# Routing in smaller steps between the maxima, and the maxima's DMAs on ScalarE's queue

## The chip, the cores and the metric

One NeuronCore of a Trainium2 chip. TensorE (PE; its weight loads are shown apart as PEld), VectorE (DVE), ScalarE (ACT) and GpSimd (POOL) compute; SyncE (SP) only issues DMAs. The metric is the device time of one execution in microseconds (us).

## The reference

A batch of 8 sequences of 512 tokens with 256 features passes four residual blocks: attention a (causal, with ALiBi), a mixture of experts, attention b (its scores are multiplied by a decay), and the same mixture again. Cut to what matters:

```python
x = x + attention_a(layernorm(x))     # 16 heads of 16, softmax(q k / 4 + alibi, causal)
x = x + experts(layernorm(x))
x = x + attention_b(layernorm(x))     # softmax(q k * exp(-0.01 |i - j|) / 16)
x = x + experts(layernorm(x))

def experts(x):
    scores = sigmoid(x @ gate.T)                      # 32 experts
    sfc = scores + bias
    keep the 4 best of 8 groups (by the group's max of sfc), and in them the 6 best experts
    tw = scores of the 6, over their sum, * 2.5
    return sum over the 6 of tw * expert(x)  +  shared_expert(x)
```

## The kernel before

`attention()` runs twice, as stage a (`decayed` false) and stage b (`decayed` true); after each, `experts()` runs the routed experts over rows that the stage has scattered to DRAM. Within a stage, engine programs are written by hand and meet at semaphores. The order on each engine is the order in which the code is written.

A stage runs eight rounds, one for each batch n. Round n has four groups g of four heads, and each group has ND steps d (4 in stage a, 8 in stage b). QUARTER = ND / 4, so (g, quarter) names sixteen places of a round. In each step PE makes the scores of group g (`scores`), and the first-pass scores of a group two ahead (`pass1`), whose row maxima VectorE takes (`maximum`, L1157); the first-pass tiles go through a ring of three PSUM banks (`rbank`), in which every later product of the round must also take its bank. ACT takes the exponentials (`exps`), and PE multiplies by v (`weigh`).

The maxima of a group are used as extra rows of the query stack: PE turns them (`transpose_max`), ACT and VectorE split them into a high and a low half (`split_max`; tile `mhl`), and `load_max` stores these to DRAM (L515) and loads them back as rows of the stack (L520). Both are DMAs of SP. They stand in SP's program between the other transfers of the round: the loads of the stacks (`load_stack`, L503 and L506), the stores of the next batch's q and k halves (`store_halves`, L490), `load_x` and `keep_x`. SP waits for `ml_ready` before the store, and for `m_out` (the store has landed) before the loads; what stands behind in its program waits too.

`stages(g, d, ...)` is the table of what else happens at a place: the projections of batch n+1 ("xT", "q", "k", "v"), the output of attention of batch n-1 ("onT", "y"), and the routing of batch n-1: "rln" and "rscale" (layer norm; GpSimd's `route_roots`, L649, stands between them), "rxT", "rlog" (logits), "rchoose" 0 to 2 and "rplace" (the 6 of 32), "rrank", and the shared expert "rup", "rdown". "ln" and "scale" with 2 are the layer norm of batch n+2. VectorE does a place's part after the step's maxima, after `split_max` and after `copy_o`.

GpSimd in a round of stage b: `place_v` (v of the last group), then in turns `collect` (7 DMAs that bring batch n+2 of x and add to it the six expert rows per token, each waiting for the one before) and `scatter` (24 indirect DMAs, L656, that send the routed rows of batch n-2), then `route_roots(n-1)`, then `roots(n+2)`. `collect` of batch n+2 begins only when `keep_x(n+1)` has stored the tile that it overwrites; `keep_x(1)` stands at the end of SP's round 0.

After round 7 the list `end` routes batch 7 with nothing beside it. There GpSimd sends all 24 scatters of batch 6, then runs `route_roots(7)`; VectorE's `route_scale` waits for both, because batch 7's rows go to the tile `xr` from which the scatters of batch 6 read (semaphore `sent`). Then come the logits, the choice, the ranks (`idx`), and 24 scatters of batch 7. SP meanwhile loads the expert weights into `w_exp` (L597, L599) and, when VectorE knows how many rows each expert has, writes 32 blocks of padding (L609).

## Time and profile before

| | us |
|---|---|
| median of 3 runs | 2999.21 (2998.9 to 3015.24) |
| the profiled execution | 3009.85 |
| its span in the trace | 3008.2 |

The chain that ended last, as the page gives it, reaches back only over the last 80 us (the final sums), so the waits have to be read stage by stage. In the profiled execution stage a's rounds lie between 66 and 812 us, its end up to 926, stage b's rounds between 1388 and 2457, its end up to 2558; the experts and the final sums fill the rest.

### The profile page before, as it was taken

The page shows a single profiled execution, that of the slowest core. Times are in us where ns is not written, and L with a number is a line of the kernel's source. Part 1 is how long each engine was busy: PE and PEld are TensorE (multiplying, and loading weights), DVE is VectorE, ACT ScalarE, POOL GpSimd, SP SyncE. Part 2 cuts the span into 40 slices and gives each one's busy share as a digit, 9 for nine tenths or more (in the row PEclk, how much of TensorE's full clock was granted, in tenths as well). Part 3 has the DMA queues.
Part 4 walks back from the last instruction along what each step waited for, and adds up shares of the span by engine and source line. Part 5 has one row for each costly group of instructions (what it writes and reads, how often), then busy time and mean ns, then how long its engine had stood idle before and what let it go on. Part 6 is the DMA issues. An engine that isn't in the chain of part 4 may idle for free. (4 is left out here: it accounts for less than half of the span.)

```text
span 3008.2 us, 54323 instructions
## 1 busy us (share of the span) xinstructions
PE 2388.0 (79%) x15044; PEld 1628.4 (54%) x15045; DVE 1615.6 (54%) x5714; ACT 1202.9 (40%) x2439; POOL 927.8 (31%) x985
## 2 busy tenths in 40 slices
PE   4998888899837999827659888888789972899980
PEld 2555454455517999813324445444445541899970
DVE  4665555566524666535335555555456632566657
ACT  2333223233305666622324444343345530566650
POOL 0003303321444666610011314040403333466650
PEclk7998879889858999956869899897889996999995
DMA  5435424533485666575546556464646337666659
GB/s 152 109 91 152 129 70 135 150 104 98 134 282 181 192 187 188 163 195 117 111 88 125 159 118 177 98 180 87 171 90 175 113 132 243 223 192 187 191 165 371
DMA packets 294495, 467.98 MB, mean 156 GB/s; under 512 B 36168, under 2 KB 196056, under 8 KB 294312
## 3 DMA queue, kind: packets, MB, share of 16 engines
q1 hardware_dynamic: 226976, 314.42, 38.1%
q0 software_dynamic: 63120, 147.38, 16.9%
q10 hardware_dynamic: 4224, 4.19, 0.4%
q8 instruction: 67, 1.10, 0.2%
q14 instruction: 108, 0.88, 0.1%
HBM read 263.23 MB, written 202.72 MB: 155 GB/s over the span
## 5 line engine op out<-in xcount | busy, mean ns | idle before, releaser
L1015 ACT ACTIVATE pt_b<-s_b,sfac_b 128x512 f32<-128x512 f32 (+3 forms) x512 | 381.4, 791 | 431.8 <-PE s_b L764 428.8
L1537 POOL DMA_INDIRECT ys<-ey,eplace x448 | 432.3, 965 | 323.1 <-issue 186.9
L1157 DVE CUSTOM_DVE_ANT_0 r_b<-r_b,dwin_b 128x512 f32<-128x512 f32 x512 | 343.2, 716 | 277.5 <-PE r_b L741 267.1
L1568 PEld LDWEIGHTS ebg<-exT,ewup 128*128 128x128 f32 x3584 | 472.5, 193 | 31.6 <-DVE ewup L1639 6.7
L1568 PE MATMUL ebg<-exT,ewup 128*128 128x128 f32 x3584 | 477.3, 276 | 3.2 <-DVE ehT L1646 3.0
L1639 DVE COPY ewup<-w_exp 128x512 f32 x448 | 191.8, 428 | 322.7 <-PE ebg L1568 229.7
L761 PE MATMUL s_b<-stacks 104*128 104x128 f32 (+3 forms) x1024 | 295.5, 384 | 41.2 <-DMA stacks<-m 26.6
L741 PE MATMUL r_b<-stacks 96*128 96x512 f32 x512 | 209.7, 490 | 134.0 <-DVE mcol_b L1157 73.2
L1157 DVE CUSTOM_DVE_ANT_0 r_a<-r_a,cwin_a 128x128 f32<-128x128 f32 (+3 forms) x512 | 240.2, 515 | 129.4 <-PE r_a L741 110.5
L1015 ACT ACTIVATE pt_a<-s_a 128x1024 f32<-128x1024 f32 (+3 forms) x256 | 170.6, 702 | 282.5 <-PE s_a L764 281.7
L761 PEld LDWEIGHTS s_b<-stacks 104*128 104x128 f32 x1024 | 166.2, 204 | 196.2 <-issue 134.5
L1576 PE MATMUL eby<-w_exp,ehT 128*128 x896 | 268.6, 382 | 1.1 <-ACT ey L1613 1.1
L741 PE MATMUL r_a<-stacks 96*128 96x128 f32 (+3 forms) x512 | 173.0, 424 | 93.9 <-DVE mcol_a L1157 51.8
L1613 ACT ACTIVATE ey<-eby,ext 128x256 f32<-128x256 f32 x448 | 212.3, 474 | 83.6 <-PE eby L1576 74.8
L1559 PE MATMUL ebx<-ident,ext 128*128 128x128 f32 x896 | 173.1, 275 | 72.6 <-DMA ext<-xs 72.6
L656 POOL DMA_INDIRECT xs<-xr_b,idx_b x192 | 188.1, 979 | 135.3 <-DVE idx_b L1289 70.2
L656 POOL DMA_INDIRECT xs<-xr_a,idx_a x192 | 185.5, 966 | 131.1 <-issue 69.0
L780 PE MATMUL o_b<-pt_b,v_b 128*32 128x512 f32 (+3 forms) x2048 | 209.9, 484 | 1.4 <-ACT pt_b L1015 1.2
L1604 ACT COPY exT<-ebx 128x256 f32<-128x256 f32 x448 | 167.0, 373 | 72.5 <-PE ebx L1559 72.1
L1608 ACT ACTIVATE eth<-ebg 128x128 f32<-128x128 f32 x448 | 124.4, 278 | 147.8 <-PE ebg L1568 145.8
L741 PEld LDWEIGHTS r_b<-stacks 96*128 96x128 f32 x512 | 89.7, 212 | 153.0 <-DVE mcol_b L1157 87.6
L741 PEld LDWEIGHTS r_a<-stacks 96*128 96x128 f32 x512 | 93.4, 219 | 134.6 <-DVE mcol_a L1157 85.8
(292 smaller groups left out, 3426.0 us busy)
## 6 DMA issues: line engine op xcount, KB each, us to landing
stacks<-qk SPq DMA_DIRECT2D x320, 256.0 KB, 5.4
ext<-xs SPq DMA_DIRECT2D x448, 160.0 KB
w_exp<-ys SPq DMA_DIRECT2D x8, 3072.0 KB
xl_b<-ys POOLq DMA_DIRECT2D x42, 512.0 KB, 10.3
w_exp<-in_gu SPq DMA_DIRECT2D x4, 4096.0 KB, 27.4
qk<-hi_b SPq DMA_DIRECT2D x64, 256.0 KB
qk<-hi_a SPq DMA_DIRECT2D x48, 256.0 KB
qk<-lo_b SPq DMA_DIRECT2D x48, 256.0 KB
```

The costliest lines, as they stand in the source:

```text
L656: nc.gpsimd.indirect_dma_start(xs_dram, bass.IndirectOffsetOnAxis(ap=idx[:, i, k:k + 1], axis=0), xr[:, i, :], None).then_inc(sent, 16)
L741: nc.tensor.matmul(bank[:, 0:cols], qst[0][g][0:96, h, qb * P:(qb + 1) * P], kst[g][0:96, h, 0:cols], start=True, stop=True).then_inc(p1_m ...
L761: nc.tensor.matmul(sbank[pair][:, hh, q0:q1], kst[g][:, h, kb * P:(kb + 1) * P], qst[f][g][:, h, q0:q1], start=True, stop=False)
L780: mm = nc.tensor.matmul(obank[32 * h:32 * h + 32, q0:q1], v[:, kb, at:at + 32], pt[d % 2][h // 2][:, h % 2, q0:q1], start=d == 0, stop=d = ...
L1015: nc.scalar.activation(pt[d % 2][pair][:, :, q0:q1], sbank[pair][:, :, q0:q1], ACT.Exp, scale=sfac[:, f, kb:kb + 1] if decayed else 1.0).t ...
L1157: nc.vector.tensor_tensor_reduce(out=bank[:, 0:cols], in0=bank[:, 0:cols], in1=other, scale=1.0, scalar=LOW, op0=ALU.mult if decayed else ...
L1537: nc.gpsimd.indirect_dma_start(ys_dram, bass.IndirectOffsetOnAxis(ap=at, axis=0), y[q % NB][:], None).then_inc(y_out[q % NB], 16)
L1559: mm = nc.tensor.transpose(bx[q % 2][:, c, :], xt[q % NX][:, c * P:(c + 1) * P], ident[:])
L1568: mm = nc.tensor.matmul(bg[q % 2][:, half, :], wup[q % 2][:, (2 * c + half) * FI:(2 * c + half + 1) * FI], xT[q % 2][:, c, :], start=c == ...
L1576: nc.tensor.matmul(by[q % 2][:, :], hT[q % NH][:], w_exp[:, bass.ds(w + DC * 2 * FI, D)], start=True, stop=True).then_inc(y_mm, 1)
L1613: nc.scalar.activation(y[q % NB][:], by[q % 2][:], ACT.Copy, scale=xt[q % NX][:, bass.ds(column, 1)]).then_inc(y_ready, 1)
L1639: nc.vector.tensor_copy(wup[q % 2][:], w_exp[:, bass.ds(w, DC * 2 * FI)]).then_inc(wup_ready, 1)
```

## The change

Three things change.

`load_max` is split into `store_max` and `load_max`, both issued by ACT: the store after the exponentials of step d = QUARTER, the loads after those of step d = 2 QUARTER. ACT now waits for `ml_ready`, `m_in` and `m_out`. SP loses 64 stores and 96 loads, and `keep_x(1)` moves to the front of its round 0 in stage b.

VectorE's routing is cut into twelve steps ("rln" 0 and 1, "rscale" 0 and 1, "rchoose" 0 to 5, "rplace" 0 to 2 in two places), and the layer norm of batch n+2 into four ("stats", "aggr", "norm" 0 and 1). A new table `quiet` sets them directly behind two maxima, ahead of `split_max` and `copy_o`; the layer norm of batch n+2 comes earlier than before in stage b ((2, 2) and (3, 0) instead of (3, 0) and (3, 2)), and `roots(n+2)` on GpSimd with it. In stage b "rup" 1 goes from (2, 3) to (3, 2).

The last batch's rows get a buffer of their own, `xr_last`, laid over `pt`, which is free by then; `route_scale` of the last batch no longer waits for `sent` (the wait moves to just ahead of the write of `idx`), and `route_roots(B - 1)` stands between the 12th and the 13th of the 24 scatters.

```diff
+    def quiet(g, quarter, half, first, more):
+        at = (g, quarter, half)
+        routed = {
+            (1, 3 if decayed else 2, 0): [("rln", 0)], (1, 3 if decayed else 2, 1): [("rln", 1)],
+            (2, 0, 0): [("rscale", 0)], (2, 0, 1): [("rscale", 1)],
+            (2, 3, 0): [("rchoose", 0)], (2, 3, 1): [("rchoose", 1)],
+            (3, 0, 0): [("rchoose", 2)], (3, 0, 1): [("rchoose", 3)],
+            (3, 1, 0): [("rchoose", 4)], (3, 1, 1): [("rchoose", 5)],
+            (3, 2, 0): [("rplace", 0)], (3, 2, 1): [("rplace", 1), ("rplace", 2)],
+        }.get(at, [])
+        ahead = {
+            (2, 2, 0): [("stats", 2)], (2, 2, 1): [("aggr", 2)],
+            (3, 0, 0): [("norm", 0)], (3, 0, 1): [("norm", 1)],
+        } if decayed else {
+            (1, 3, 0): [("stats", 2)], (1, 3, 1): [("aggr", 2)],
+            (2, 1, 0): [("norm", 0)], (2, 1, 1): [("norm", 1)],
+        }
+        return routed * (not first) + ahead.get(at, []) * more
...
+        xr_last = weights[:, 1].rearrange("p j a l -> p (j a l)")[:, 0:TB * XW].rearrange("p (t x) -> p t x", t=TB)
...
             def round_(n, first, second, more, last):
-                load_max(n, 1)
+                if first and owed is not None:
+                    keep_x(1)
...
-                if first and owed is not None:
-                    keep_x(1)
...
             for i in range(TB):
+                if i == TB // 2:
+                    route_roots(B - 1)
                 scatter(B - 2, i, 0, TOPK)
-            route_roots(B - 1)
...
+            def store_max(n, r):
+                k = G * n + r
+                wait_alone(act, ml_ready, k + 1)
+                wait_alone(act, m_in, 16 * NMI * k)
+                act.dma_start(m_rows.rearrange("k (f r) t -> k f r t", r=2),
+                              mhl[:].bitcast(F32).unsqueeze(1).broadcast_to([HG * TB, forms, 2, P])).then_inc(m_out, 16)
+            def load_max(n, r):
+                wait_alone(act, m_out, 16 * (G * n + r + 1))
+                for f in range(forms):
+                    row = 96 + 4 * f
+                    act.dma_start(qst[f][r % G][row:row + 2 * forms, :, :].bitcast(F32),
+                                  m_rows.rearrange("(h q) r t -> r h q t", q=TB)).then_inc(m_in, 16)
...
                         exps(n, g, d)
                         if moves_max(g, d, last):
                             split_max(ring, n, g + 1)
+                        if d == QUARTER and moves_max(g, 0, last):
+                            store_max(n, g + 1)
+                        if d == 2 * QUARTER and moves_max(g, 0, last):
+                            load_max(n, g + 1)
...
+                if part == 0:
+                    dve.wait_ge(rrstd_ready, m + 1)
+                    if not isinstance(m, int) or m < B - 1:
+                        wait(dve, sent, 16 * TB * TOPK * m)
...
-                        for r, i in tiles(g, d, last):
-                            maximum(ring, n, r, i)
+                        some = tiles(g, d, last)
+                        for part in range(2 // QUARTER):
+                            for r, i in some[part * 2:part * 2 + 2]:
+                                maximum(ring, n, r, i)
+                            for name, r in quiet(g, d // QUARTER, d % QUARTER + part, first, more):
+                                stage(ring, n, name, r)
```

SyncE's program at the start of round 0 of stage b, from the last stack load of the prologue. Before:

```order
L503 DMA stacks<-qk 32x4x512 x2
L506 DMA stacks<-qk 32x4x512
L515 DMA m<-mhl_b 32x1x256
L520 DMA stacks<-m 4x16x128 x2
L515 DMA m<-mhl_b 32x1x256
L520 DMA stacks<-m 4x16x128 x2
L490 DMA qk<-hi_b 8x16x512
```

The same place after:

```order
L523 DMA stacks<-qk 32x4x512 x2
L526 DMA stacks<-qk 32x4x512
L541 DMA x_mid<-xl_b 128x4x256
L510 DMA qk<-hi_b 8x16x512
```

The stores and loads of the maxima (`m`) are gone, and the store of `keep_x(1)` (`x_mid<-xl_b`) stands ahead of the halves of batch 1.

ScalarE's program in the second group (g = 1) of that round, from the exponentials of its first step. After:

```order
L1034 ACTIVATE pt_b<-s_b,sfac_b 128x1024 x4
L1011 ACTIVATE mhl_b<-r_b 16x128
L996 ACTIVATE hi_b<-r_b 128x512 x2
L1034 ACTIVATE pt_b<-s_b,sfac_b 128x2x128 x2
L1034 ACTIVATE pt_b<-s_b,sfac_b 128x2x384 x2
L1018 DMA m<-mhl_b 32x1x256
L1034 ACTIVATE pt_b<-s_b,sfac_b 128x2x256 x4
L1026 DMA stacks<-m 4x16x128 x2
```

Before, the rows are the same without the two DMA rows. The store stands behind step 2 of 8, the loads behind step 4.

VectorE's program in the loop's round of stage b, at the first two steps of the third group (g = 2); `ISA r_b,mcol_b` is a maximum. Before:

```order
L1157 ISA r_b,mcol_b<-r_b,dwin_b 128x512
L1157 ISA mcol_b 128x1
L1168 SCALAR_TENSOR_TENSOR mhl_b<-r_b,mhl_b 16x128
L1173 REGISTER_ALU
L1174 COPY oT_b<-o_b 128x512
L57 REGISTER_ALU
L1211 TENSOR_SCALAR xr_b<-xa_b,rmv_b,rrstd_b 128x256 x4
```

The same place after:

```order
L1186 ISA r_b,mcol_b<-r_b,dwin_b 128x512
L1186 ISA mcol_b 128x1
L57 REGISTER_ALU
L1244 TENSOR_SCALAR xr_b<-xa_b,rmv_b,rrstd_b 128x256 x2
L1197 SCALAR_TENSOR_TENSOR mhl_b<-r_b,mhl_b 16x128
L1202 REGISTER_ALU
L1203 COPY oT_b<-o_b 128x512
```

Half of `route_scale`, with its wait for GpSimd's `rrstd`, now stands ahead of `split_max` and `copy_o`; the other half follows the next step's maxima.

## Rows read from the trace of the kernel before

**Rows 1.** Busy time by engine in one stretch: PE, PEld, DVE, ACT, POOL; then PE's clock
```profile
265.00:365.00 100.00, 81.37 (x422) 47.97 (x421) 54.26 (x216) 27.68 (x46) 22.16 (x26) 0.85 0.41 108
```

**Rows 2.** Waits of VectorE, whole span: us in total, times, longest
```profile
DVE stats_b L1102 <- DMA xl_b<-ys: 56.7, 1, 56.7
...
DVE stats_a L1102 <- DMA xl_a<-in_x: 23.9, 4, 7.3
...
DVE xr_b L1211 <- POOL rrstd_b L649: 3.4, 3, 1.8
```

**Rows 3.** Waits of PE in stage b's rounds 1 to 7
```profile
PE r_b L741 <- DVE mcol_b L1157: 73.2, 11, 56.6
PE r_b L741 <- DMA stacks<-qk: 29.3, 5, 8.2
PE s_b L761 <- DMA stacks<-m: 20.2, 3, 10.3
PE s_b L761 <- ACT pt_b L1015: 13.3, 10, 6.0
```

**Rows 4.** Waits of PE in stage a's rounds 1 to 7
```profile
PE r_a L741 <- DVE mcol_a L1157: 46.9, 64, 3.6
PE r_a L741 <- DMA stacks<-qk: 22.6, 5, 6.6
```

**Rows 5.** Waits of SP's queue, whole span: the loads of the maxima for their store
```profile
SPq L520 <- DMA m<-mhl_b: 104.7, 32, 16.1
...
SPq L520 <- DMA m<-mhl_a: 94.2, 32, 12.6
```

**Rows 6.** Timeline, round 0 of stage b: start, length, what, idle before
```profile
1387.26 1.22 PE L761 MATMUL s_b<-stacks 104*128 104x512 f32 x2 [6.42 <-DMA stacks<-m]
...
1480.93 52.19 SPq L534 DMA_DIRECT2D x_mid<-xl_b  x2
...
1489.58 0.82 POOL L641 DMA_DIRECT2D xl_b<-x_mid  x1 [93.97 <-DMA x_mid<-xl_b]
...
1535.58 0.80 PE L741 MATMUL r_b<-stacks 96*128 96x512 f32 x1 [56.64 <-DVE mcol_b L1157]
```

**Rows 7.** Timeline, end of stage a: GpSimd, VectorE and SP's queue
```profile
811.18 1.04 POOL L656 DMA_INDIRECT xs<-xr_a,idx_a  x1 [31.37 <-DVE idx_a L1289]
...
825.68 0.42 DVE L1204 TENSOR_SCALAR rve_a<-rmv_a 128x4 f32<-128x4 f32 x1
...
841.35 1.04 POOL L649 TENSOR_TENSOR rrstd_a<-rve_a,mhalf_a 128x4 f32<-128x4 f32 x1
...
846.07 1.38 DVE L1211 TENSOR_SCALAR xr_a<-xa_a,rmv_a,rrstd_a 128x256 f32<-128x256 f32 x4 [19.96 <-DMA xs<-xr_a,idx_a]
...
863.76 1.81 SPq L605 DMA_DIRECT2D xs<-pt_a  x4
...
872.15 0.18 DVE L1289 TENSOR_SCALAR idx_a<-slot_a 128x24 uint32<-128x24 f32 x1
...
881.99 23.89 SPq L609 DMA_DIRECT2D xs<-pt_a  x32
```

**Rows 8.** Timeline, end of stage b: the same
```profile
2451.26 1.04 POOL L656 DMA_INDIRECT xs<-xr_b,idx_b  x1 [40.60 <-DVE idx_b L1289]
...
2470.62 0.17 DVE L1204 TENSOR_SCALAR rve_b<-rmv_b 128x4 f32<-128x4 f32 x1
...
2486.20 1.38 DVE L1211 TENSOR_SCALAR xr_b<-xa_b,rmv_b,rrstd_b 128x256 f32<-128x256 f32 x4 [15.41 <-DMA xs<-xr_b,idx_b]
...
2505.62 1.81 SPq L605 DMA_DIRECT2D xs<-pt_b  x4
...
2520.79 23.62 SPq L609 DMA_DIRECT2D xs<-pt_b  x32
```

**Rows 9.** Timeline, round 3 of stage b, start of the third group
```profile
1901.41 1.58 POOL L649 TENSOR_TENSOR rrstd_b<-rve_b,mhalf_b 128x4 f32<-128x4 f32 x1
...
1903.11 1.45 DVE L1211 TENSOR_SCALAR xr_b<-xa_b,rmv_b,rrstd_b 128x256 f32<-128x256 f32 x4 [0.98 <-POOL rrstd_b L649]
```

More of the change, by code:

```diff
@@ L175, in stages @@
             (1, 2): ([("y", 0)], [], []),
-            (1, 3): ([("rln", 0)], [], [("v", 0)]),
-            (2, 0): ([("rscale", 0)], [], []),
+            (1, 3): ([], [], [("v", 0)]),
             (2, 1): ([("rxT", 0)], [("oT", 1)], []),
             (2, 2): ([("rlog", 0), ("rup", 0)], [], []),
-            (2, 3): ([("rchoose", 0), ("rup", 1)], [], []),
-            (3, 0): ([("rchoose", 1)], [], [("ln", 2)] * more),
-            (3, 1): ([("rchoose", 2)], [("oT", 2)], []),
-            (3, 2): ([("rplace", 0)], [], [("scale", 2)] * more),
+            (3, 1): ([], [("oT", 2)], []),
+            (3, 2): ([("rup", 1)], [], []),
             (3, 3): ([("rrank", 0), ("rdown", 0)], [], []),
@@ L238, in attention @@
                   + [("p1", 4, i) for i in range(HG * TB)] + [("mT", 4)] + [("p1", 5, i) for i in range(HG * TB)])
-    end = [("oT", -1), ("onT", 0), ("y", 0), ("rln", 0), ("rscale", 0), ("rxT", 0), ("rlog", 0), ("rup", 0), ("rchoose", 0),
-           ("rchoose", 1), ("rchoose", 2), ("rplace", 0), ("rrank", 0), ("rup", 1), ("rdown", 0)]
+    end = [("oT", -1), ("onT", 0), ("y", 0), ("rln", 0), ("rln", 1), ("rscale", 0), ("rscale", 1), ("rxT", 0),
+           ("rlog", 0), ("rup", 0), *[("rchoose", r) for r in range(6)], *[("rplace", r) for r in range(3)],
+           ("rrank", 0), ("rup", 1), ("rdown", 0)]
     plan_end = [k for stage, r in end for k in banks_of(stage, r)] + [("tables", 0), ("tables", 1)]
@@ L272, in attention @@
         v = sb("v", [P, TB, H * (HD + 1) + 32 - (HD + 1)])
-        pt = [[sb(f"pt{i}{j}", [P, 2, L]) for j in range(2)] for i in range(2)]
+        weights = sb("pt", [P, 2, 2, 2, L])
+        pt = [[weights[:, i, j] for j in range(2)] for i in range(2)]
         oT = sb("oT", [P, L])
@@ L508, in load_stack @@
                                  ).then_inc(st_ready[g], 16)
-            def load_max(n, r):
-                k, g = G * n + r, r % G
-                wait_alone(sp, ml_ready, k + 1)
-                wait(sp, m_in, 16 * NMI * k)
-                sp.dma_start(m_rows.rearrange("k (f r) t -> k f r t", r=2),
-                             mhl[:].bitcast(F32).unsqueeze(1).broadcast_to([HG * TB, forms, 2, P])).then_inc(m_out, 16)
-                sp.wait_ge(m_out, 16 * (k + 1))
-                for f in range(forms):
-                    row = 96 + 4 * f
-                    sp.dma_start(qst[f][g][row:row + 2 * forms, :, :].bitcast(F32),
-                                 m_rows.rearrange("(h q) r t -> r h q t", q=TB)).then_inc(m_in, 16)
             def load_x(n):
@@ L675, in round_ @@
                 for g in range(1, G):
-                    if more and g == (G - 1 if decayed else 1):
+                    if more and g == (2 if decayed else 1):
                         roots(n + 2)
@@ L1250, in choose @@
                     at(nc.vector.tensor_scalar_add(biased, biased, 0.0))
-                else:
+                elif part == 4:
                     for i in range(TB):
@@ L1255, in choose @@
                     at(nc.vector.tensor_copy(topr[:, :, 0:TOPK], top[:, :, 0:TOPK]))
+                else:
                     for i in range(TB):
@@ L1342, in stage @@
                 if name == "ln":
-                    variances(n + r)
+                    variances(n + r, 0)
+                    variances(n + r, 1)
                 elif name == "scale":
-                    scale(n + r)
+                    scale(n + r, 0)
+                    scale(n + r, 1)
+                elif name == "stats":
+                    variances(n + r, 0)
+                elif name == "aggr":
+                    variances(n + r, 1)
+                elif name == "norm":
+                    scale(n + 2, r)
                 elif name == "xT":
@@ L1360, in stage @@
                 elif name == "rplace":
-                    place(n - 1)
+                    place(n - 1, r)
                 elif name == "rup":
```

144 lines of the change are left out of this document (76 added, 68 removed).

## The prediction

> **What bounds the kernel now.** I read three views: the windows, to see which engine is full in a stage; the waits of each engine, to see what ends its idle time; and the timeline at the places that the waits name. The windows show PE as the fullest engine of a round (81.4 of 100 us in stage a's loop), VectorE at 54 and ACT at 28, and PE's mean clock at 0.85 of full speed [rows 1]. So a round is PE's work plus PE's waits, and what fills an engine other than PE costs nothing until PE waits for it. The waits of PE in rounds 1 to 7 have few sources: VectorE's maxima, which free the three banks of the ring (73.2 us in stage b, 46.9 in stage a), the stacks from DRAM (29.3 and 22.6), and in stage b the rows of the maxima (20.2) and ACT (13.3) [rows 3, 4]. Of the 73.2, one wait of 56.6 is not of this kind: VectorE itself waits there for batch 2 of x [rows 2, 6]. Outside the rounds the end of each stage is a chain: scatters of batch 6, GpSimd's root, VectorE's scale, the choice, `idx`, the scatters of batch 7, with VectorE idle for 19.96 and 15.41 us in it [rows 7, 8]. Times below are differences within the profiled execution (3009.85 us, 10.6 above the median); I take their sum off the median, 2999.2.
>
> **The change part by part.**
>
> Round 0 of stage b. `keep_x(1)` is issued only at 1480.93, behind everything else of SP's round, and GpSimd has stood 93.97 us at its first `collect` of batch 2, since 1395.6 [rows 6]. From 1489.58 the seven transfers go out one by one, VectorE waits 56.7 us for them [rows 2], and PE with it for 56.64, until 1535.58 [rows 6]. After, the store leaves as soon as batch 1 is collected. GpSimd had all of batch 1 behind it at 1395.6, and between the store's issue and its release lay 8.7 us (1480.93 to 1489.58), so the seven transfers can start between 1396 and 1405 and, at the pace of the rows (46.0 us from the first one to PE's going on), be over by about 1450. VectorE asks for them now at (2, 2), half a group (16 us) earlier in the round than before (PE's wait began at 1478.9), so about 1463. The wait goes: -55, with bounds of -45 (halves of batch 1 stored beside them slow the transfers) and -58. What is late next there is nothing that I can see.
>
> Start of stage b. PE's first scores wait 6.42 us for the first maxima, whose store stood behind sixteen stack loads [rows 6]. From ACT's queue: between 0 and -6.4; -5, since a store with nothing ahead is a matter of the mean of rows 5 (below), not of 6.
>
> End of stage a. 24 scatters take 841.35 - 811.18 = 30.2 us, 1.26 each, so the 12th is out at 826.3; VectorE's variance is ready at 825.68 + 0.42 = 826.1. With the root (1.04) between the scatters, the scale can start at 827.6 instead of 846.07: -18.5 [rows 7]. Two things could hold it. The write of `idx` now waits for batch 6's scatters: they end one root later, at 842.4, and land 4.7 later (846.07 - 841.35), at 847.1, while `idx` comes at 872.15 - 18.5 = 853.7; this holds nothing. And SP's 32 blocks of padding, 23.89 us of issue, start when VectorE has the counts (881.99), but not before SP is done with the rows ahead, 863.76 + 1.81 = 865.6: at most -16.4. I take -16, from -10 (the scatters of batch 7 meet these blocks earlier and slow each other) to -18.
>
> End of stage b. Here the 12th scatter is out at 2451.26 + 15.1 = 2466.4, but the variance only at 2470.8, so GpSimd stands for 4.4 us, the scale starts at 2472.0 instead of 2486.20: -14.2; SP's bound is 2520.79 - 2507.43 = 13.4 [rows 8]. -13, from -8 to -14.
>
> Stage a, batch n+2 of x. SP issues `load_x` behind the store and load of the maxima, and the load waits for the store: up to 12.6 us [rows 5]. VectorE waits four times, 23.9 us, for that x [rows 2], and PE 22.6 for the stack queued behind it [rows 4]. After, SP issues both right behind the halves. They still stand in SP's queue behind those halves, so they don't land as early as they are issued; and VectorE asks half a step earlier. Between 0 and -22.6; I take half a wait of 6 us in each of four rounds, -12.
>
> VectorE's steps. The longest waits in rows 4 (3.6) lie at the loop's end behind "rrank" and "rdown", which stay whole; four of them leave 46.9 - 14.4 = 32.5 us to the other 60. In stage b, 73.2 - 56.6 = 16.6 [rows 3]. A step after two maxima instead of a whole stage keeps the ring moving, but instructions and semaphore steps stay the same in number. Between 0 and -49; I take half of stage a's, -16, and two thirds of stage b's, whose waits follow the stages that are cut most ("rchoose", "rplace", with the layer norm beside them), -11.
>
> Stage b, third group. The maxima (20.2) and the stacks (29.3) [rows 3] come earlier, but what is late next stands ready: in round 3 GpSimd reaches `route_roots` at 1901.41, behind its seven collections, and VectorE's scale follows at 1903.11, after 0.98 us of waiting [rows 9], 3.4 in three rounds in all [rows 2]. GpSimd's work is not touched, so the rounds with collections can't pass this point sooner, while half of the scale, with that wait, now stands ahead of `split_max` and `copy_o`. Between -49.5 and +10 (2 us in each of five rounds); -6.
>
> ACT's queue. ACT now issues 64 stores and 96 loads, and waits three times a group. ACT is the idlest of the three compute engines in rows 1, and PE waits for it 13.3 us in stage b [rows 3]: 0 if the gaps cover it, +13 if that wait doubles; +5.
>
> The waits that the loads have for their store average 104.7 / 32 = 3.3 and 94.2 / 32 = 2.9 us, with 16.1 and 12.6 as the longest, where the halves stand ahead in SP's queue [rows 5]. I take it that a queue without these halves ahead of it gets the mean or less. The Trainium skill, page "DMA: Bandwidth & Descriptors", section "Issuing engines are not separate DMA queues", speaks against this: DMAs of SP, ACT and GpSimd run on the same 16 engines and interleave, and issuing from several saves only issue time. The same page, section "Queues, rings and completion order", has each DMA engine take turns between the queues by packets, which would let a short store pass a long queue. No row of this trace has two of these queues with a short store on one, so I give the first reading a case of its own.
>
> Sum: -55 - 5 - 16 - 13 - 12 - 16 - 11 - 6 + 5 = -129, so **2870 us**.
>
> **Rivals.**
>
> 1. The store gains nothing by its queue. Where the halves are under way (the second group of each round) it lands after 12.6 us as now, but on ACT, which waits for it a quarter of a group later: a group of stage a is 746 / 32 = 23.3 us, a quarter 5.8, so ACT and its exponentials stand 6.8 us in six rounds, +41; in stage b GpSimd's chain covers the like. The start of stage b gives nothing (+5). 2916. This is where the first section of the Trainium skill's page leads. For it: the same 16 engines carry all. Against: the averages of rows 5 lie far below their longest waits, on the same engines, so order in the queue matters.
>
> 2. New waits on VectorE in stage b. The scale ahead of `split_max` costs the 10 above and the 6 is not gained; the statistics of batch n+2, a quarter and more earlier, meet collections that end some 10 us after GpSimd's last issue, with 8 us in each of four rounds: +32. 2918. For it: 1901.41 in rows 9 lies at the end of that chain. Against: (2, 2) comes half a group (16 us) after that row.
>
> 3. Slower: every store on ACT's queue lands as late as the longest. 12.6 - 5.8 in stage a, 16.1 - 7.9 in stage b (a group there is 31.6 us without the long wait), for 31 groups each: +465, so 3335. It decides from 2.1 us of ACT's standing per group (129 / 62), that is from landings of 8 to 10 us on average. Against: averages of 2.9 and 3.3.
>
> 4. More than forecast: all of rows 3 and 4 that I halved goes too, another 75 us, as PE also keeps its clock: 2795.
>
> **How the numbers follow.** The forecast has 0.66, with 2825 to 2912 as its own range; the first rival 0.11, the second 0.13, the third 0.02, the fourth 0.05; 0.03 is left for a change that doesn't do its work (the long wait of round 0 stays in another place, and with it half of the rest), near 2970. The range of 8 in 10 takes the ends of the large unknowns (steps, stage b's third group) and most of the first two rivals: 2815 to 2922. A measurement of this kernel can tell about 1% (30 us) from no change: faster 0.94, within 0.03, slower 0.03.
>
> **What would show it.** No VectorE wait for `xl_b<-ys` in round 0 of stage b; the scale 18 and 14 us nearer to the first scatter at the two ends, and the last padding blocks 16 and 13 us earlier; the waits of PE for VectorE's maxima halved; the wait of VectorE for `rrstd` in stage b grown to several us in each of five rounds; ACT's loads of the maxima waiting 3 us or less for their store. Wrong would be: ACT standing at `m_out` for over 5 us in most groups, or VectorE at "stats" in stage b.

## The result and the profile after

| | before | after |
|---|---|---|
| median, us | 2999.06 (2987.98 to 3015.24, 4 runs) | 2913.75 (2911.18 to 2928.08, 4 runs) |
| the profiled execution | 3009.85 | 2914.67 |

The ratio is 0.9721, with a 95% interval from 0.9667 to 0.9776: faster by 85 us, inside the range, where 129 had been forecast. To see where the 95.2 us between the two profiled executions lie, I cut both traces at the same work: VectorE's copy of a group's outputs (`copy_o`), which occurs four times a round, and GpSimd's first scatters. For stage a after, rounds 1 to 7 lie between these two rows of VectorE's timeline (start, length, what, idle before):

```profile
141.61 0.69 DVE L1203 COPY oT_a<-o_a 128x512 f32<-128x512 f32 x1 [1.00 <-PE o_a L783]
...
827.35 0.69 DVE L1203 COPY oT_a<-o_a 128x512 f32<-128x512 f32 x1
```

which is 685.7 us. The same two copies stood at 142.02 and 811.49 before: 669.5. All the parts, cut that way:

| us | before | after | difference | forecast |
|---|---|---|---|---|
| up to round 1 of stage a | 142.0 | 141.6 | -0.4 | |
| stage a, rounds 1 to 7 | 669.5 | 685.7 | **+16.3** | -28, and part of ACT's +5 |
| end of a, to batch 7's first scatter | 61.6 | 42.3 | -19.3 | -16 with the next row |
| from there to the first expert's rows | 53.7 | 56.7 | +3.0 | |
| experts, start of stage b | 501.9 | 503.0 | +1.1 | -5 |
| stage b, round 0 | 133.2 | 76.9 | **-56.3** | -55 |
| stage b, rounds 1 to 7 | 895.4 | 869.3 | -26.1 | -17, and part of ACT's +5 |
| end of b, to batch 7's first scatter | 54.8 | 40.8 | -14.0 | -13 with the next row |
| from there to the first expert's rows | 54.1 | 55.6 | +1.5 | |
| the rest | 442.0 | 441.1 | -0.9 | |

So three of four places came out near the size worked out (stage b's rounds 1 to 7 only in part for the reason given, as shown below), and stage a's rounds went the other way, by 44 us or so.

**Round 0 of stage b.** The timeline, SyncE's queue, GpSimd and VectorE, in answer to [rows 6]:

```profile
1383.13 0.41 SPq L541 DMA_DIRECT2D x_mid<-xl_b  x1
...
1401.79 1.29 POOL L646 DMA_DIRECT2D xl_b<-ys  x1 [4.28 <-DMA xl_b<-x_mid]
...
1452.72 1.28 POOL L646 DMA_DIRECT2D xl_b<-ys  x1 [5.13 <-DMA xl_b<-ys]
...
1471.69 1.40 DVE L1128 BATCH_NORM_STATS2 stats_b<-xl_b 128x6 f32<-128x256 f32 x4
```

The store leaves 98 us earlier, the last of the transfers is issued at 1452.72, and VectorE finds batch 2 there (no idle time in the last row). The wait of 56.7 us in [rows 2] has no successor.

**The waits of TensorE in stage a's rounds 1 to 7** (us in total, times, longest), in answer to [rows 4]:

```profile
PE r_a L744 <- DVE mcol_a L1186: 37.2, 84, 3.6
PE r_a L732 <- DVE mcol_a L1186: 22.9, 4, 7.2
PE r_a L744 <- DVE mhl_a L1197: 4.8, 11, 0.5
PE r_a L744 <- DVE on_a L1212: 4.4, 4, 1.1
PE r_a L744 <- DMA stacks<-qk: 4.3, 1, 4.3
```

The wait for the stacks has gone from 22.6 us to 4.3 and the one for maxima from 46.9 to 37.2. But the second row is new: L732 is the projection of v at (1, 3), and it waits four times, 5.7 us each, for maxima. What VectorE is doing then is seen in its waits over the whole span, in answer to [rows 2], and in the timeline of one of the four places:

```profile
DVE stats_a L1128 <- DMA xl_a<-in_x: 24.6, 4, 7.3
DVE xr_b L1244 <- POOL rrstd_b L651: 10.0, 5, 3.5
```

```profile
369.63 2.19 SPq L510 DMA_DIRECT2D qk<-hi_a  x1
...
372.09 2.23 SPq L533 DMA_DIRECT2D xl_a<-in_x  x1
...
380.82 1.99 PE L732 MATMUL r_a<-wv_a,xT_a 128*128 128x256 f32 x8
...
386.98 1.40 DVE L1128 BATCH_NORM_STATS2 stats_a<-xl_a 128x6 f32<-128x256 f32 x4 [6.22 <-DMA xl_a<-in_x]
...
388.96 3.78 PE L732 MATMUL r_a<-wv_a,xT_a 128*128 128x256 f32 x8 [6.15 <-DVE mcol_a L1186]
```

VectorE stands 6.22 us for x with two maxima of the quarter still behind it, TensorE cannot get a bank back and stands 6.15 us in the middle of the projection. The load had been issued at 372.09, right behind the last of the halves' stores (369.63), and was there 14.9 us later. In the same place of the trace before, these are the rows:

```profile
379.84 0.42 SPq L526 DMA_DIRECT2D xl_a<-in_x  x1
...
384.50 1.41 DVE L1102 BATCH_NORM_STATS2 stats_a<-xl_a 128x6 f32<-128x256 f32 x4 [5.31 <-DMA xl_a<-in_x]
```

Issued at 379.84, it was there 4.7 us later. The load leaves 7.75 us earlier and lands 2.5 later; counted from the start of its round, which began 3.5 us later, it leaves 11.2 us earlier and lands one earlier. It now takes its place behind the halves' transfers, where before it left only when the maxima's store behind them had landed.

TensorE's own work also takes longer there: eight of the projection's matmuls take 1.99 us ahead of that wait and eight 3.78 behind it. The window behind the wait, after (columns as in [rows 1], the granted clock is the third figure from the end):

```profile
388.00:391.00 3.00, 2.04 (x5) 1.68 (x6) 1.96 (x11) 0.00 (x0) 0.92 (x1) 0.50 1.08 211
```

The granted clock stands at 0.50, 1.2 in place of 2.4 GHz. Before, it was at 0.50 in this window too, behind a wait of 4.38 us for the stacks, but there the slow work was first-pass tiles and not the projection. From the groups by line of stage a's rounds 1 to 7 (busy us, mean ns of one, idle before), after and before:

```profile
L732 PE MATMUL r_a<-wv_a,xT_a 128*128 128x256 f32 x96 | 31.9, 494 | 22.9 <-DVE mcol_a L1186 22.9
```

```profile
L729 PE MATMUL r_a<-wv_a,xT_a 128*128 128x256 f32 x96 | 23.5, 401 | 0.0
```

The projection as a whole takes 8.4 us longer, beside the 22.9 of waiting. For the stage as a whole this clock is not the loss, as rounds 1 to 7 show (columns as in [rows 1]), before and after:

```profile
142.02:811.49 669.47, 588.67 (x3224) 346.99 (x3224) 385.72 (x1526) 204.41 (x338) 161.72 (x182) 0.88 0.42 114
```

```profile
141.61:827.35 685.74, 600.08 (x3224) 345.74 (x3224) 380.05 (x1527) 203.45 (x338) 162.81 (x183) 0.89 0.42 112
```

TensorE's busy time grew by 11.4 of the 16.3 us and its idle time (the stretch less the busy time) by 4.9 only, from 80.8 to 85.7. The granted clock over the stage is no lower than before, so it doesn't explain the longer busy time, and what does stays open.

**The two ends.** GpSimd and VectorE at the end of stage a, in answer to [rows 7]:

```profile
825.42 1.04 POOL L658 DMA_INDIRECT xs<-xr_a,idx_a  x1 [29.37 <-DVE idx_a L1331]
...
842.18 1.04 POOL L651 TENSOR_TENSOR rrstd_a<-rve_a,mhalf_a 128x4 f32<-128x4 f32 x1 [1.80 <-DVE rve_a L1235]
843.25 1.41 DVE L1244 TENSOR_SCALAR pt_a<-xa_a,rmv_a,rrstd_a 128x256 f32<-128x256 f32 x4 [1.16 <-POOL rrstd_a L651]
...
869.64 0.96 POOL L658 DMA_INDIRECT xs<-pt_a,idx_a  x1 [11.17 <-DVE idx_a L1331]
```

The scale follows the first scatter by 17.8 us in place of 34.9: 17.1 gained, for 18.5 worked out. In stage b ([rows 8]) it is 20.6 in place of 34.9: 14.4, for 14.2.

**The waits of TensorE in stage b's rounds 1 to 7**, in answer to [rows 3] (here up to 2345 us; up to the last copy, at 2375.5, only ACT's row grows, to 12.9 us):

```profile
PE r_b L744 <- DMA stacks<-qk: 34.8, 6, 8.3
PE o_b L783 <- DVE oT_b L1203: 13.4, 10, 2.6
PE s_b L764 <- ACT pt_b L1034: 12.3, 9, 4.7
PE r_b L707 <- DVE mcol_b L1186: 9.7, 5, 2.8
PE r_b L863 <- DVE mcol_b L1186: 8.2, 6, 1.4
PE s_b L764 <- DMA stacks<-m: 6.9, 4, 2.3
```

The maxima at the first pass, 16.6 us without the long wait, which lies in round 0, have left the list; the rows of the maxima fell from 20.2 to 6.9; the copy of the outputs, now behind the first route step of a group, is new with 13.4. New too are 8.2 us at L863, the second product of the shared expert. All in all the waits hardly fell. The windows of these rounds, before and after, and that product, before and after:

```profile
1561.90:2457.25 895.35, 791.27 (x5018) 437.61 (x5018) 500.13 (x1593) 392.15 (x574) 213.26 (x221) 0.91 0.54 131
```

```profile
1506.20:2375.47 869.27, 772.84 (x5018) 428.95 (x5018) 496.03 (x1593) 392.60 (x574) 212.44 (x221) 0.93 0.55 135
```

```profile
L860 PE MATMUL r_b<-wsd_b,shT_b 128*128 128x256 f32 x112 | 33.9, 469 | 0.8 <-DVE mcol_b L1157 0.2
```

```profile
L863 PE MATMUL r_b<-wsd_b,shT_b 128*128 128x256 f32 x112 | 26.0, 385 | 8.2 <-DVE mcol_b L1186 8.2
```

Of the 26.1 us gained, 7.7 are idle time (104.1 to 96.4) and 18.4 busy time (791.3 to 772.8), at a granted clock of 0.93 in place of 0.91. The product at L863 is 7.9 us shorter and waits 8.2 in front of it; it stands behind "rup" 1, which the change moved.

### The profile page after: what moved, and what is told of

Its sections match the earlier page's. It is cut to its first block and busy times, and to the rows that moved or that the text cites. A ratio compares the mean times of both kernels' runs of the same rounds, so it can differ in the third digit from the quotient of the medians.

```text
span 2913.0 us, 54407 instructions
## 1 busy us (share of the span) xinstructions
PE 2376.5 (82%) x15044; PEld 1618.5 (56%) x15045; DVE 1606.2 (55%) x5714; ACT 1202.2 (41%) x2439; POOL 926.0 (32%) x985
## 5 line engine op out<-in xcount | busy, mean ns | idle before, releaser
L764 PE MATMUL s_b<-stacks 104*128 104x128 f32 (+3 forms) x1024 | 288.5, 376 | 31.3 <-ACT pt_b L1034 18.8
L744 PE MATMUL r_b<-stacks 96*128 96x512 f32 x512 | 200.4, 475 | 68.1 <-DMA stacks<-qk 66.1
L1667 ACT ACTIVATE ey<-eby,ext 128x256 f32<-128x256 f32 x448 | 212.7, 475 | 84.4 <-PE eby L1630 75.0
L783 PE MATMUL o_b<-pt_b,v_b 128*32 128x512 f32 (+3 forms) x2048 | 203.6, 471 | 15.2 <-DVE oT_b L1203 14.0
L658 POOL DMA_INDIRECT xs<-xr_b,idx_b x168 | 164.3, 978 | 91.3 <-issue 51.8
L658 POOL DMA_INDIRECT xs<-xr_a,idx_a x168 | 162.2, 965 | 91.6 <-issue 62.0
L1613 PEld LDWEIGHTS ebx<-ident,ext 128*128 128x128 f32 x896 | 114.2, 144 | 76.7 <-DMA ext<-xs 76.7
```

Source lines behind the costliest of these rows:

```text
L658: nc.gpsimd.indirect_dma_start(xs_dram, bass.IndirectOffsetOnAxis(ap=idx[:, i, k:k + 1], axis=0), routed(m)[:, i, :], None).then_inc(sent, 16)
L744: nc.tensor.matmul(bank[:, 0:cols], qst[0][g][0:96, h, qb * P:(qb + 1) * P], kst[g][0:96, h, 0:cols], start=True, stop=True).then_inc(p1_m ...
L764: nc.tensor.matmul(sbank[pair][:, hh, q0:q1], kst[g][:, h, kb * P:(kb + 1) * P], qst[f][g][:, h, q0:q1], start=True, stop=False)
L783: mm = nc.tensor.matmul(obank[32 * h:32 * h + 32, q0:q1], v[:, kb, at:at + 32], pt[d % 2][h // 2][:, h % 2, q0:q1], start=d == 0, stop=d = ...
L1613: mm = nc.tensor.transpose(bx[q % 2][:, c, :], xt[q % NX][:, c * P:(c + 1) * P], ident[:])
L1667: nc.scalar.activation(y[q % NB][:], by[q % 2][:], ACT.Copy, scale=xt[q % NX][:, bass.ds(column, 1)]).then_inc(y_ready, 1)
```

## The experiments

Executions of one kernel differ by up to 1%, and a stage of identical code by 10 us or so. The runs were also made on different chips: the kernel before had a median of 2996.8 us beside the runs from keep_first to x_first, of 3007.2 beside x_old and the three versions steps_b, steps_b_x and steps_b_xc, and of 3008.1 beside copy_first, best_again and route_late. Between these groups and the changed kernel (2999.1) the ratios compare better than the medians. And a traced execution need not be a typical one: those of x_first, x_old and steps_b_xc are the slowest executions of their kernels. So, beside each time, the table gives the two stages' rounds 1 to 7 as cut above, from the profiled execution of each kernel; experiments that leave a stage's code alone are further readings of it.

| kernel | median, us (runs) | ratio to before, 95% | a, rounds 1 to 7 | b, round 0 | b, rounds 1 to 7 |
|---|---|---|---|---|---|
| before | 2999.06 (4) | | 669.5 | 133.2 | 895.4 |
| after | 2913.75 (4) | 0.9721 (0.9667 to 0.9776) | 685.7 | 76.9 | 869.3 |
| keep_first | 2948.10 (4) | 0.9818 (0.9755 to 0.9880) | 676.7 | 79.6 | 888.2 |
| sp_queue | 2918.10 (4) | 0.9698 (0.9637 to 0.9760) | 688.7 | 79.3 | 867.7 |
| steps_old | 2934.74 (4) | 0.9764 (0.9702 to 0.9826) | 669.1 | 86.2 | 894.7 |
| x_first | 2909.48 (4) | 0.9677 (0.9613 to 0.9741) | 674.3 | 80.2 | 883.4 |
| x_old | 2905.20 (6) | 0.9654 (0.9621 to 0.9686) | 672.0 | 79.2 | 884.5 |
| steps_b | 2905.19 (6) | 0.9650 (0.9620 to 0.9679) | 669.3 | 79.0 | 873.4 |
| steps_b_x | 2901.98 (6) | 0.9637 (0.9598 to 0.9675) | 655.1 | 86.9 | 878.5 |
| copy_first | 2906.47 (6) | 0.9648 (0.9607 to 0.9689) | 675.5 | 76.9 | 870.0 |
| steps_b_xc | 2865.92 (6) | 0.9522 (0.9491 to 0.9553) | 646.9 | 82.2 | 872.9 |
| best_again (the same) | 2883.26 (6) | 0.9581 (0.9540 to 0.9622) | 653.8 | 78.1 | 870.1 |
| route_late | 2932.64 (2) | 0.9744 (0.9689 to 0.9799) | 685.7 | 79.9 | 868.8 |

My theory after the result: round 0 of stage b and the two ends came from SyncE's order and from the buffer; stage a lost its gain because VectorE's wait for x now stands in front of maxima. The rivals: ScalarE's queue cost stage a the time; or the small steps themselves did.

**keep_first.** The kernel before with one line moved:

```diff
             def round_(n, first, second, more, last):
+                if first and owed is not None:
+                    keep_x(1)
                 load_max(n, 1)
...
-                if first and owed is not None:
-                    keep_x(1)
```

> The kernel before with one edit: stage b's row load-and-keep of batch 1 (keep_x(1)) at the front of SyncE's round 0, everything else as before, the maxima still on SyncE's queue. If the stall of round 0 of stage b was SyncE's order alone (the theory), the wait of 56.6 us for VectorE's maxima goes and the time falls by 50 to 58 us, to 2941 to 2949. If it needs the maxima on ScalarE's queue as well (the rival), the next store of maxima is held behind the rows on SyncE and less than 20 us are gained (2980 or more).

Measured 2948.1, about 50 us less than the runs of the kernel before beside it, and round 0 took 79.6 us in place of 133.2. SyncE issued the store at 1390.08, 7.5 us ahead of the next store of maxima. The order alone does it; ScalarE's queue isn't needed. More than half of what the change gained is this one line (a ratio of 0.9818 against 0.9721).

**sp_queue.** The changed kernel, with `load_max` as it was, among SyncE's transfers:

```diff
+                load_max(n, 1)
                 if not first:
                     load_stack(n, 3)
...
                     store_halves(n + 1)
+                load_max(n, 2)
                 if more and owed is None:
                     load_x(n + 2)
...
-                        if d == QUARTER and moves_max(g, 0, last):
-                            store_max(n, g + 1)
-                        if d == 2 * QUARTER and moves_max(g, 0, last):
-                            load_max(n, g + 1)
```

> The changed kernel with the stores and loads of the maxima back on SyncE's queue, at the places that they had before. Theory (VectorE's wait for x and the steps cost stage a its gain, the queue is worth little): stage a's rounds stay at 686 us within 5, TensorE's wait at project_v stays near 22.9 us, the total is 0 to 15 us above the changed kernel (2914 to 2929). Rival (the queue of ScalarE costs stage a time, since its loads wait for the store and hold the exponentials): stage a's rounds fall back to about 670 us and the total to 2895 to 2905. Other rival (the queue is what shortened stage b's rounds 1 to 7 by 26 us): the total rises by 20 us or more.

Measured 2918.1, with both stages' rounds as in the changed kernel (688.7 and 867.7): the intervals of the two ratios overlap nearly whole. Both rivals on the queue fall. The wait at the projection of v, forecast near 22.9 us, is 30.0 in this trace. The 32 loads of the maxima wait 92.5 and 113.1 us for their stores again, as in [rows 5]:

```profile
SPq L540 <- DMA m<-mhl_b: 113.1, 32, 13.0
...
SPq L540 <- DMA m<-mhl_a: 92.5, 32, 13.1
```

but this is idle time of a queue that TensorE waits for only where the rows come late: 12.7 us in place of 6.9 in stage b.

**steps_old.** The table of small steps undone, in both stages; each old lump runs its pieces in one place. In stage b "rup" 1 and GpSimd's `roots(n+2)` go back as well:

```diff
-            (3, 2): ([("rup", 1)], [], []),
...
+            (2, 3): ([("rchoose", 0), ("rchoose", 1), ("rup", 1)], [], []),
...
+            (1, 3): ([], [], [("v", 0)] + [("ln", 2)] * more),
+            (2, 0): ([("rscale", 0), ("rscale", 1)], [], []),
...
-        routed = {
...
+        return []
...
-                    if more and g == (2 if decayed else 1):
+                    if more and g == (G - 1 if decayed else 1):
```

> The changed kernel with VectorE's route and normalisation steps at the places and in the lumps of before (table of stages undone, GpSimd's roots back as well), queue, tail and row order as changed. Theory: stage a's rounds return from 686 to about 668 us, since the wait for x stands behind the maxima of its quarter again, and project_v waits under 3 us; stage b's rounds 1 to 7 lose part of their 26 us, so the total is 2896 to 2918. Rival (the steps are worth in both stages what was forecast, 16 and 11 us, and something else cost stage a its time): the total rises by 20 to 30 us, to 2935 or more, and stage a's rounds get longer than 686 us.

Measured 2934.7. Both stages went back to their times of before: 669.1 and 894.7. So the new table of steps, with what moved beside it, cost stage a time and saved it in stage b; the rival, a gain in both, is out, though the total came out where the rival had it, since stage b lost all of its gain and not a part. With the other readings of the same code, stage a takes 669.1 to 676.7 in four executions with the old lumps (mean 671.2) and 675.5 to 688.7 in four with the small steps (683.9): +12.7. Stage b's rounds 1 to 7 take 888.2 to 895.4 in three (892.8) and 867.7 to 884.5 in seven (875.1): -17.7. The +16.3 and -26.1 of the first pair of traces lie at the far ends of that scatter.

TensorE's busy and idle time in the same traces (averages of four and four for stage a, of three and seven for stage b) say more. In stage a, idle time is 84.4 us with the old lumps and 85.6 with the small steps, busy time 586.8 and 598.4: the loss is busy time. In stage b, idle time is 103.7 and 99.7, busy time 789.1 and 775.4, the granted clock 0.92 and 0.93: most of the gain is busy time at a higher clock, and only 4 us are waits. Whether the small steps gave stage b its gain, or the move of "rup" 1, isn't shown, since every version has both or neither; in stage a, where "rup" 1 kept its place, the product behind it takes 500 to 534 ns a matmul with either table, and in stage b 469 to 510 before the move and 385 to 403 after it.

**x_first.** The changed kernel, x ahead of the halves:

```diff
+                if more and owed is None:
+                    load_x(n + 2)
                 if not last:
                     store_halves(n + 1)
-                if more and owed is None:
-                    load_x(n + 2)
```

> The changed kernel with one edit on SyncE: in stage a the load of x for the batch after next stands ahead of the stores of the projections' halves, not behind them, so that it is issued about 26 us earlier. Theory: VectorE's wait for x (24.6 us in four rounds) and TensorE's wait at project_v (22.9 us) go to under 2 us, stage a's rounds 2 to 5 get 5 to 8 us shorter each, and the total falls by 20 to 30 us, to 2884 to 2894. Rival (the time went with the clock or the steps, and x only took its place): project_v's wait goes but the total falls by less than 8 us. A rival on the other side: the 512 KB of x delay the halves' stores and TensorE waits for the next batch's stacks by 5 us a round, the total is unchanged.

VectorE's wait for x and the wait at the projection of v are gone (its matmuls take 404 ns again), and rounds 2 to 5 are shorter by 3.4 us each (416.1 in place of 429.7), not by 5 to 8. The total fell by 4 us only (13 by the ratios), which the intervals can't tell from nothing: of 20 to 30 forecast, stage a shows 11 (17.0 less idle time, 5.5 more busy time), and stage b, the same code as in the changed kernel, took 14 more in this execution. The waits of TensorE in stage a show where a part went:

```profile
PE r_a L744 <- DVE mcol_a L1186: 32.5, 75, 3.6
PE r_a L744 <- DMA stacks<-qk: 18.6, 5, 4.7
```

The stacks' wait of before is back with 18.6 of its 22.6 us: behind the wait for x stood the one for the stacks, as the rival on the other side has it.

**x_old.** The changed kernel, with the steps on x back behind their quarters' maxima, and the small route steps kept:

```diff
-            (1, 3): ([], [], [("v", 0)]),
-            (2, 1): ([("rxT", 0)], [("oT", 1)], []),
+            (1, 3): ([], [], [("v", 0)] + [("ln", 2)] * more),
+            (2, 1): ([("rxT", 0)], [("oT", 1)], [("scale", 2)] * more),
...
-        } if decayed else {
-            (1, 3, 0): [("stats", 2)], (1, 3, 1): [("aggr", 2)],
-            (2, 1, 0): [("norm", 0)], (2, 1, 1): [("norm", 1)],
-        }
+        } if decayed else {}
```

> The changed kernel with only stage a's three steps on x (statistics, variance, scaling) put back behind the maxima of (1,3) and (2,1); the route's steps stay small and in their new places. Theory (what stage a lost is the wait for x in the middle of (1,3), which holds TensorE at project_v): stage a's rounds 668 to 676, no wait at project_v, the total 2898 to 2906. Rival (the route's small steps cost it): stage a's rounds 680 to 688, the total as the changed kernel's.

Stage a's rounds took 672.0 us, in the forecast 668 to 676, and the total is 2905.2, in the forecast too. TensorE's idle time in these rounds is 72.2 us, where the four traces with the wait in front of maxima have 82.7 to 90.1: the place of the wait costs stage a some 13 us, as large as the whole loss. The projection of v takes 402 ns a matmul here, as in the other executions without a wait in it (386 to 418), where the four with one have 489 to 508. The route's small steps, which remain, gain nothing against the lumps' 671.2: idle time is 12 us lower than with the lumps (84.4), and busy time 13 higher (599.9 for 586.8).

**steps_b and steps_b_x.** Stage a's lumps of before, stage b's small steps; in the second, x first as above:

```diff
...
     def quiet(g, quarter, half, first, more):
+        if not decayed:
+            return []
```

> The changed kernel with the route and normalisation steps of stage a alone put back into the lumps and places of before; stage b keeps the twelve small steps. Theory (the small steps cost stage a 16 us and give stage b 25): stage a's rounds return to 667 to 677 us, stage b's rounds 1 to 7 stay at 868 to 884, and the total is 8 to 18 us under the changed kernel, 2896 to 2906. Rival (the two stages' times differ from one execution to the next by as much, and the steps are worth nothing in either): the total stays within 5 us of the changed kernel's.

> As steps_b, and with the load of x ahead of the halves' stores on SyncE's queue. Theory (in the old lumps the wait for x ends in TensorE's 24.5 us for the next stacks' halves or maxima, and an earlier x takes it away): VectorE's wait for x under 2 us, stage a's rounds 650 to 660, the total 2878 to 2892. Rival (an earlier x in front of the halves' stores only delays the stacks, as in the changed kernel with x first, where TensorE waited 18.6 us for them): stage a's rounds stay at 665 to 675 and the total within 5 us of steps_b's.

steps_b came out as the theory has it (2905.2; 669.3 and 873.4). In steps_b_x stage a's rounds fell to 655.1, in the forecast 650 to 660: the wait for the stacks is down to 9.8 us and the one for x is gone. So that wait had cost some 14 us in its old place too. The total, 2902.0, is not told apart from steps_b's and misses its forecast, since round 0 and the later rounds of stage b, the same code in both, took 13 us longer in the trace.

**copy_first.** The changed kernel with stage b's small steps behind the correction and the copy:

```diff
+                            if not decayed:
+                                for name, r in quiet(g, d // QUARTER, d % QUARTER + part, first, more):
+                                    stage(ring, n, name, r)
                         if moves_max(g, d, last):
                             split_max(ring, n, g + 1)
                         if d == 0 and not (first and g == 0):
                             copy_o(n, g - 1)
+                        if decayed:
+                            for name, r in quiet(g, d // QUARTER, d % QUARTER, first, more):
+                                stage(ring, n, name, r)
```

> The changed kernel with one edit: in stage b VectorE's small steps stand behind the correction of the maxima and the copy of the group's outputs, as the lumps of before did; stage a is left as changed. Theory (at the first step of a group the small steps hold the copy, and with it TensorE's weighing and the next transposition of maxima): TensorE's wait of 13.4 us for the copy goes, stage a's rounds stay at 674 to 689, and the total falls by 15 to 36 us, to 2878 to 2899. Rival (the 36 us by which the version with three edits beat the one with two came from a chance of the run): the total stays within 8 us of the changed kernel's.

The wait for the copy has left the list, and the waits for the stacks and for the rows of the maxima are longer (44.6 and 13.8 us in place of 34.8 and 6.9); stage b's rounds took 870.0 us in place of 869.3. By the medians the total fell by 7 us, as the rival has it; by the ratios, 0.9648 for 0.9721, by 22, as the theory has it. So this run decides nothing.

**steps_b_xc and best_again.** The three edits together, run twice.

> As steps_b_x, and in stage b VectorE's small steps stand behind the correction of the maxima and the copy of the group's outputs, not ahead of them. Theory (the step of the row scaling, with its wait for GpSimd, holds the copy and with it TensorE's weighing by 13.4 us in seven rounds): that wait goes to under 3 us, stage b's rounds 1 to 7 get 6 to 13 us shorter. Rival (the place decides nothing, since the wait moves to the next maxima): the total within 5 us of steps_b_x's.

> The version with three edits once more (stage a's lumps of before, x loaded ahead of the halves' stores, stage b's small steps behind the copy), for its time and a second profile. Theory (each edit takes a wait away that the change had added or moved): 2856 to 2882 again, stage a's rounds 645 to 658, stage b's rounds 1 to 7 at 845 to 873. Rival (its first time was low by chance): 2890 to 2905.

In steps_b_xc the wait for the copy is down to 0.5 us, as the theory has it, and stage b's rounds are 5.6 us shorter than in steps_b_x (6 to 13 forecast); the total is 36 us lower, where the rival had 5. Of the two medians, 2865.9 and 2883.3, the second lies a microsecond above its upper forecast, and both intervals lie below the changed kernel's. This version beats both: the changed kernel by 30 and 48 us (42 and 60 by the ratios), the one before by 4.2 and 4.8%. Stage a's rounds, 646.9 and 653.8, are the shortest of all. TensorE's longest waits there, in the trace of the second:

```profile
PE r_a L750 <- DVE mcol_a L1192: 58.5, 69, 3.6
PE r_a L750 <- DMA stacks<-qk: 7.8, 3, 5.7
```

TensorE waits for maxima longer at the first pass than in the changed kernel (58.5 us in 69 pieces for 37.2 in 84), but not at the projection of v, and VectorE nowhere for x. Most of what stage a gained on the changed kernel is again busy time: 574.7 us in place of 600.1, idle time 79.2 in place of 85.7, at a granted clock of 0.91 in place of 0.89. What the copy's edit is worth the traces don't say (by the ratios 35 us in steps_b_xc, 17 in best_again, 22 alone): stage b's rounds are 871.0 on average in the three traces with that edit and 875.1 in the seven without.

**route_late.** The changed kernel with `route_roots(B - 1)` behind all scatters of batch 6, the buffer kept:

```diff
-                if i == TB // 2:
-                    route_roots(B - 1)
                 scatter(B - 2, i, 0, TOPK)
+            route_roots(B - 1)
```

> The changed kernel with GpSimd's root for the last batch's route put back behind all 24 scatters of the batch before, the buffer of its own kept. Theory (both halves of the change at the ends are needed: the buffer lets VectorE scale and route while scatters run, and the root between the scatters lets it begin that early): from the last copy of outputs to the first scatter of the last batch 56 to 60 us at both ends in place of 42.3 and 40.8, the total 20 to 30 us above the changed kernel. Rival (the buffer does it alone): 42 us at both ends, the total unchanged.

From the last copy to batch 7's first scatter 56.3 and 51.3 us, in place of 42.3 and 40.8: the first in the forecast, the second under it. The total is 19 us higher (7 by the ratios), under the forecast either way, from two executions. The buffer alone saves 5.3 and 3.5 us of the 19.3 and 14.0, so the rival is out; what the root's place would save without the buffer no run shows. The timeline at the end of stage a:

```profile
856.77 1.04 POOL L651 TENSOR_TENSOR rrstd_a<-rve_a,mhalf_a 128x4 f32<-128x4 f32 x1
857.85 1.38 DVE L1243 TENSOR_SCALAR pt_a<-xa_a,rmv_a,rrstd_a 128x256 f32<-128x256 f32 x4 [15.02 <-POOL rrstd_a L651]
...
884.08 1.04 POOL L658 DMA_INDIRECT xs<-pt_a,idx_a  x1 [26.27 <-DVE idx_a L1330]
```

VectorE has its buffer, and waits 15.02 us for the root behind the scatters.

## Why the prediction was right, and where it was not

- **Round 0 of stage b** (-55): -56.3, and -53.6 from the one moved line. The working held to its details: the collections begin at 1401.8 and are over soon after 1452.7, where 1396 to 1405 and 1450 had been forecast.
- **The two ends** (-16, -13): -16.3 and -12.5 up to the experts' first rows. In stage a 3.0 of the 19.3 were given back: SyncE's rows ahead of the padding and the padding itself ended 80.8 us after the last copy in place of 94.4, 13.6 earlier, within the term's bounds.
- **Start of stage b** (-5): nothing. From the store of the first maxima to the issue of its loads it was 6.8 us in place of 12.3, and TensorE waited 3.69 us for them in place of 6.42. But it waited 2.8 us longer for the first stack (29.58 for 26.82), and 1.10 for the second group's rows, which are now stored at a later step: +1.2 in all.
- **Stage a, batch n+2 of x** (-12): here the prediction failed. It took 0 as the worst and counted the stacks' wait as gone for good. The stacks' wait did go (22.6 to 4.3), but x landed only one us earlier in its round, and VectorE asks for it in front of two maxima, not behind them; so the wait came back at the projection of v (22.9). That cost 13 us of idle time (x_old). I had written that VectorE asks half a step earlier, and did not ask who is queued behind it. In stage b the second rival priced exactly this wait, and none came there; in stage a, where the transfer was known to be late by 23.9 us, I did not price it.
- **VectorE's steps, stage a** (-16): the waits for maxima fell by nearly what was worked out (46.9 to 32.9 us in x_old) and the time did not. In rounds 2 to 5 of x_old TensorE is idle for 13.3 us a round, where the four executions with the old lumps have 16.2, but busy for 91.4 where they have 89.4. Over rounds 1 to 7 the six traces with the small steps in stage a are busy for 592.8 to 605.6 us, the seven with the old lumps for 571.4 to 590.0. The prediction counted waits and took the work as fixed; that step failed, and why the same work takes longer stays open.
- **VectorE's steps and the third group in stage b** (-11 and -6): -26.1 in the first pair of traces, -17.7 over all. The size is right, the mechanism only in part: the waits that the terms count as going (maxima, rows of the maxima) went, but others came (the copy 13.4, L863 8.2, the stacks 5.5 more), so idle time fell by 7.7 us in the pair and by 4 over all. The rest is busy time at a higher granted clock, which only the fourth rival had thought of, so that the forecast of 17 was met is in part luck. What raised the clock, and whether the steps or "rup" 1 did it, stays open. The wait for `rrstd` grew to 10.0 us in five rounds, the 2 us each of the bound.
- **ACT's queue** (+5): sp_queue gives nothing either way. ScalarE stood for its loads in 8 of 62 groups, 20.2 us in stage a and 10.7 in stage b:

```profile
ACT pt_a L1034 <- DMA m<-mhl_a: 20.2, 5, 4.9
...
ACT pt_b L1034 <- DMA m<-mhl_b: 10.7, 3, 5.9
```

The first rival had this at 6.8 us in six rounds and a price of 41; it was 4.0 in five, and without a price. Where the store met the halves (371.97) it had landed 7.5 us later, in place of the 12.6 of [rows 5]. The Trainium skill, page "DMA: Bandwidth & Descriptors", section "Issuing engines are not separate DMA queues", says that a second issuing engine saves only issue time; of the total, the run with the maxima back on SyncE agrees (2918.1 and 2913.8). The section "Queues, rings and completion order" of that page has each DMA engine take turns between the queues that have work for it, which would let a short store pass a long queue; that single store agrees with it, though not by all the wait.

The error of 44 us thus lies in stage a: its two terms, -28, came out as +16.3 in the trace, +12.7 over the executions.

## What to carry to other kernels

When a step that waits for a transfer is moved forward on an engine, price it by what then stands behind it on that engine, not by the wait alone: here the 24 us of VectorE's waiting cost stage a some 19 us behind the maxima (671.2 with the old lumps, 652 in the three traces with x first) and 12 more in front of two of them (683.9 with the small steps, 672.0 with x's steps put back). A transfer that is issued earlier but right behind others may land hardly earlier; put it ahead of them, and then look for the wait that stood behind it. A forecast from waits alone can miss in both directions: in stage a the small steps took 12 us of idle time away and added as much busy time, in stage b they came with little less waiting and 14 us less busy time. And before a reorganisation of many steps, test the one moved line: more than half of the gain was there.

## What was not expected of the hardware

The load of 512 KB took 4.7 us when it was issued after the store behind the halves had landed, and 14.9 us right behind them. Behind a wait of 6.15 us in the middle of a product the matmuls ran at 1.2 GHz for the next 5 us; over stage a's rounds the granted clock was none the lower for it (0.89, before 0.88). And executions of identical code differ by as much as a whole edit is worth (stage a's rounds by 13 us, stage b's by 17), so that one pair of traces gave +16.3 and -26.1 where the means are +12.7 and -17.7.
